# Mixing RWKV's input once, q's latent on both partition halves, and another rule for picking a bank

## What was changed

Three things are changed. RWKV's input is mixed once: ScalarE copies the turned input shifted by one column and scaled by 1 - mix, VectorE adds the input times mix from the bank (new job `mix`, which now frees the bank), and k, v and r take one product each with the loaded weights; the two scaled weight sets that GpSimd made are gone, and the first column's carry is copied one unit ahead. The latent of q fills all 128 partitions, its 64 rows twice; of a q unit's rope products the raw one uses rows 0 to 63 and the swapped one rows 64 to 127. The latent of k and v lies in a tile of its own, rows 0 to 31 for the first half of the tokens and 32 to 63 for the second, and the weights are stored twice to match. Last, `place` sorts free banks by where in the list their reader stands, not by when they were last written.

```diff
 RW = P + P // 2
-EARLY = dict(w_kv=KVR, w_q=QR, w_dec=P, w_vdec=P, w_qrope=G * RW, w_krope=G * RW, w_o=C)
+EARLY = dict(w_kv=KVR, w_q=2 * QR, w_dec=P, w_vdec=P, w_qrope=G * RW, w_krope=G * RW, w_o=C)
...
 def rwkv(u):
     name = f"rwkv_{u}"
-    tasks = [(("ln", name), 0), (("turn", name), 6), (("rk", u), 8), (("rv", u), 9), (("scan", u), 12)]
+    tasks = [(("ln", name), 0), (("turn", name), 6), (("mix", name), 7), (("rk", u), 8), (("rv", u), 9), (("scan", u), 12)]
...
-    put(n, ("ternary_load",), ("mix_weights",))
+    put(n, ("ternary_load",), ("unmix",))
...
+def reader_of(job):
+    kind, *at = job
+    if kind == "turn" and at[0].startswith("rwkv"):
+        return ("mix", *at)
+    return (READ_BY[kind], *at)
+
...
         if job[0] in READ_BY:
-            oldest = sorted(open_, key=lambda b: last_use[b])
+            oldest = sorted(open_, key=lambda b: (read_at[reader_of(holds[b])] if holds[b] is not None and is_free(b) else last_use[b]))
             bank = next((b for b in oldest if is_free(b)), oldest[0])
             if not is_free(bank):
                 kind, *at = holds[bank]
-                reader = (READ_BY[kind], *at)
+                reader = reader_of(holds[bank])
                 if kind == "content":
                     emit(("content_high", *at))
...
+        read_at[job] = len(order)
         order.append(job)
         emitted.add(job)
...
-        w_kdec = w_early[0:KVR, EARLY_AT["w_dec"]]
-        w_vdec = w_early[0:KVR, EARLY_AT["w_vdec"]]
+        w_kdec, w_vdec = w_early[:, EARLY_AT["w_dec"]], w_early[:, EARLY_AT["w_vdec"]]
         g_col = consts[0:KVR, CONST_AT["g"]]
-        w_qrope = w_early[Q0:P, EARLY_AT["w_qrope"]]
+        w_qrope = w_early[:, EARLY_AT["w_qrope"]]
...
+        (kvT_pair,) = under(("kvT_pair", 2 * KVR, H))
...
-        qkvT = [sb(f"qkvT{k}", [P, H])[:] for k in range(2)]
+        qT = [sb(f"qT{k}", [P, H])[:] for k in range(2)]
+        kvT = [kvT_pair[k * KVR:(k + 1) * KVR, :] for k in range(2)]
...
             def latent_q(k):
                 read(pe, "turn", f"pro{k}")
                 ps = take("qT", k)
-                give(nc.tensor.matmul(ps[Q0:P, :], w_q, xT[k], start=True, stop=True), "qT", k)
+                give(nc.tensor.matmul(ps[:, :], w_q, xT[k], start=True, stop=True), "qT", k)
...
             def content(k, x_):
-                rows = slice(Q0, P) if x_ == 0 else slice(0, KVR)
                 read(pe, "qT" if x_ == 0 else "kvT", k)
                 ps = take("content", k, x_)
-                w = w_qdec if x_ == 0 else w_kdec
-                give(nc.tensor.matmul(ps[:, :], w, qkvT[k][rows, :], start=True, stop=True), "content", k, x_)
+                w, src = (w_qdec, qT[k][Q0:P, :]) if x_ == 0 else (w_kdec[k * KVR:(k + 1) * KVR, :], kvT[k])
+                give(nc.tensor.matmul(ps[:, :], w, src, start=True, stop=True), "content", k, x_)
...
-                    ins = nc.tensor.matmul(ps[:, i * P:(i + 1) * P], qkvT[k][0:KVR, i * P:(i + 1) * P], w_vdec,
-                                           start=True, stop=True)
+                    ins = nc.tensor.matmul(ps[:, i * P:(i + 1) * P], kvT[k][:, i * P:(i + 1) * P],
+                                           w_vdec[k * KVR:(k + 1) * KVR, :], start=True, stop=True)
...
-                w, src = (w_qrope, qkvT[k][Q0:P, :]) if x_ == 0 else (w_krope, xT[k])
+                w, src = (w_qrope, qT[k]) if x_ == 0 else (w_krope, xT[k])
+                half = slice(0, P) if x_ == 1 else slice(0, Q0) if kind == "raw" else slice(Q0, P)
                 ps = take(kind, u)
                 start = g * RW + (P // 2 if kind == "swapped" else 0)
-                give(nc.tensor.matmul(ps[:, :], w[:, start:start + P], src, start=True, stop=True), kind, u)
+                give(nc.tensor.matmul(ps[:, :], w[half, start:start + P], src[half, :], start=True, stop=True), kind, u)
...
                 read(pe, "turn", f"rwkv_{u}")
-                pe.wait_ge(edge_moved, u + 1)
-                pe.wait_ge(mix_ready, 3)
+                pe.wait_ge(late_in, 16)
                 ps = take(name, u)
-                cols = slice(n * C, (n + 1) * C)
-                nc.tensor.matmul(ps[:, 0:W], w_own[:, cols], xw[u][:, 1:1 + W], start=True, stop=False)
-                give(nc.tensor.matmul(ps[:, 0:W], w_former[:, cols], xw[u][:, 0:W], start=False, stop=True), name, u)
+                give(nc.tensor.matmul(ps[:, 0:W], w_kvr[n], xw[u][:, 1:1 + W], start=True, stop=True), name, u)
...
                     u = int(name[-1])
-                    freed(nc.scalar.activation(xw[u][:, 1:1 + W], ps[:, 0:W], ACT.Copy), "turn", name)
+                    act.wait_ge(mix_ready, 1)
                     if u == 0:
-                        nc.scalar.activation(xw[0][:, 0:1], flag, ACT.Copy, scale=0.0).then_inc(edge_moved, 1)
+                        nc.scalar.activation(xw[0][:, 1:2], flag, ACT.Copy, scale=0.0)
                     else:
-                        last = xw[u - 1][:, widths[u - 1]:widths[u - 1] + 1]
-                        read(act, "turn", f"rwkv_{u - 1}")
-                        nc.scalar.activation(xw[u][:, 0:1], last, ACT.Copy,
-                                             scale=flag if u == 1 else 1.0).then_inc(edge_moved, 1)
+                        act.wait_ge(edge_moved, u)
+                        nc.scalar.activation(xw[u][:, 1:2], xw[u][:, 0:1], ACT.Copy, scale=unmix[:, 0:1])
+                    ins = nc.scalar.activation(xw[u][:, 2:1 + W], ps[:, 0:W - 1], ACT.Copy, scale=unmix[:, 0:1])
+                    if u + 1 < len(UNITS):
+                        ins = nc.scalar.activation(xw[u + 1][:, 0:1], ps[:, W - 1:W], ACT.Copy, scale=flag if u == 0 else 1.0)
+                    ins.then_inc(edge_moved, 1)
 
             def latent_q(k):
                 ps = full(act, "qT", k)
-                freed(nc.scalar.activation(qkvT[k][Q0:P, :], ps[Q0:P, :], ACT.Copy), "qT", k)
+                freed(nc.scalar.activation(qT[k], ps[:, :], ACT.Copy), "qT", k)
 
             def take_kv(k):
                 ps = full(act, "kvT", k)
-                freed(nc.scalar.activation(qkvT[k][0:KVR, :], ps[0:KVR, :], ACT.Copy, scale=g_col), "kvT", k)
+                freed(nc.scalar.activation(kvT[k], ps[0:KVR, :], ACT.Copy, scale=g_col), "kvT", k)
...
+            def mix(name):
+
+                u = int(name[-1])
+                W = widths[u]
+                dve.wait_ge(edge_moved, u + 1)
+                ps = full(dve, "turn", name)
+                freed(nc.vector.scalar_tensor_tensor(xw[u][:, 1:1 + W], ps[:, 0:W], mix_col, xw[u][:, 1:1 + W],
+                                                     ALU.mult, ALU.add), "turn", name)
...
-                pool.wait_ge(b_full, FIRST_STEP[G * NCHUNK // 2])
+            def set_unmix():
+
                 pool.wait_ge(late_in, 16)
                 nc.gpsimd.tensor_scalar(unmix[:], mix_col, -1.0, 1.0, ALU.mult, ALU.add).then_inc(mix_ready, 1)
-                pool.wait_ge(mix_ready, 1)
-                w = w_late[:, LATE_AT["wk"].start:LATE_AT["wr"].stop]
-                nc.gpsimd.tensor_scalar(w_own, w, mix_col, None, ALU.mult).then_inc(mix_ready, 1)
-                nc.gpsimd.tensor_scalar(w_former, w, unmix[:, 0:1], None, ALU.mult).then_inc(mix_ready, 1)
...
-    w_dec = np.concatenate([at_rows(k_dec, 0)[0:Q0], q_dec], 0)
-    early = np.concatenate([host(L0_attn_a_W_kv), host(L0_attn_a_W_q), w_dec, at_rows(host(L0_attn_a_W_vdec), 0),
-                            at_rows(rope_weights(host(L0_attn_a_W_qrope)), Q0), rope_weights(host(L0_attn_a_W_krope)),
+    twice = lambda a, axis: np.concatenate([a, a], axis)
+    w_dec = np.concatenate([twice(k_dec, 0), q_dec], 0)
+    early = np.concatenate([host(L0_attn_a_W_kv), twice(host(L0_attn_a_W_q), 1), w_dec, at_rows(twice(host(L0_attn_a_W_vdec), 0), 0),
+                            twice(rope_weights(host(L0_attn_a_W_qrope)), 0), rope_weights(host(L0_attn_a_W_krope)),
```

More of the change, by code:

```diff
@@ L258, in make_order @@
     order += [("gelu_table",)] + straight(ffn(2, 1)[:2]) + [("mlp", 2, 1), ("ffn_out", 2, 1), ("mlp", 1, 2), ("ffn_add", 2, 1)]
-    order += straight(rwkv(2)[:4]) + [("rr", 2), ("tanh", 2), ("ffn_out", 1, 2), *straight(rwkv(2)[4:5]), ("ratio", 2), ("ffn_add", 1, 2),
+    order += straight(rwkv(2)[:5]) + [("rr", 2), ("tanh", 2), ("ffn_out", 1, 2), *straight(rwkv(2)[5:6]), ("ratio", 2), ("ffn_add", 1, 2),
                                       ("store", 1)]
-    order += [("gelu_table", 2)] + straight(rwkv(2)[7:] + ffn(2, 2)) + [("store", 2)]
+    order += [("gelu_table", 2)] + straight(rwkv(2)[8:] + ffn(2, 2)) + [("store", 2)]
     spread = []
@@ L291, in place @@
     last_use = [-1] * NSHARED
-    order, emitted = [], set()
+    order, emitted, read_at = [], set(), {}
     def emit(job):
@@ L299, in is_free @@
         def is_free(b):
-            return holds[b] is None or (READ_BY[holds[b][0]], *holds[b][1:]) in emitted
+            return holds[b] is None or reader_of(holds[b]) in emitted
         if job[0] in READ_BY:
```

(21 more changed lines are left out.)

## The computation

```python
x = x + attn(ln(x))     # 16 heads, q from a latent of 64, k and v from a latent of 32, rope of 32, causal softmax
x = x + ffn(ln(x))      # 128 -> 512 -> 128, ternary weights, gelu
x = x + rwkv(ln(x))
x = x + ffn(ln(x))
...
q_c = x @ W_q                                  # latent of q
q_content, q_rope = q_c @ W_qdec, q_c @ W_qrope
q_rope = x_rope * cos + rotated(x_rope) * sin  # "raw" and "swapped" products
...
xs = pad(x, ((0, 0), (1, 0), (0, 0)))[:, :-1]  # rwkv: the token before
xm = x * time_mix + xs * (1.0 - time_mix)
k, v, r = xm @ Wk.T, xm @ Wv.T, xm @ Wr.T
k = exp(minimum(k, 60)); kv = k * v
rwkv = sigmoid(r) * (scan(kv) / scan(k))
return rwkv @ Wo.T
```

## Baseline

| | |
|---|---|
| median of 3 runs | 319.51 us |
| the profiled execution's own time | 322.71 us |
| its span, slowest core | 320.8 us |
| spans of the 8 cores | 315.7 to 320.8 us |
| TensorE matmul busy | 278.7 us, 87% |
| VectorE busy | 193.1 us, 60% |
| ScalarE busy | 149.8 us, 47% |
| GpSimd busy | 76.5 us, 24% |

### Its profile

How to read it: one execution, slowest core, us unless ns; L and a number is a source line. 1 busy time by engine, 2 the same in 40 slices (tenths; PEclk the granted TensorE clock), 3 DMA queues, 4 the chain that set the end, 5 groups by cost and what they waited for, 6 DMA issues and landing times. The chain is left out here.

```text
span 320.8 us, 5110 instructions; the slowest of 8 cores (315.7 to 320.8 us)
## 1 busy us (share of the span) xinstructions
PE 278.7 (87%) x1759; PEld 177.9 (55%) x1759; DVE 193.1 (60%) x589; ACT 149.8 (47%) x291; POOL 76.5 (24%) x76
## 2 busy tenths in 40 slices
PE   0899998978996899799998899896998988998886
PEld 0435544534554566565665657554666665556765
DVE  3128466756574897567787953968892965202370
ACT  2124544423332365453655573535566565754522
POOL 4317666643211310001249500100000002000030
PEclk9987999989587999899999999999999999999999
DMA  7943574776379588300100000000000000000000
GB/s 230 133 56 61 71 102 64 98 99 91 54 99 117 83 113 112 76 1 6 66 1 3 1 1 2 0 3 0 2 2 1 3 0 3 0 3 0 2 16 16
DMA packets 7977, 14.37 MB, mean 45 GB/s; under 512 B 1130, under 2 KB 2026, under 8 KB 7946
## 3 DMA queue, kind: packets, MB, share of 16 engines
q1 hardware_dynamic: 7104, 12.26, 25.6%
q0 software_dynamic: 272, 0.56, 1.3%
q10 hardware_dynamic: 576, 1.23, 1.2%
HBM read 4.22 MB, written 0.26 MB: 14 GB/s over the span
## 5 line engine op out<-in xcount | busy, mean ns | idle before, releaser
L907 ACT ACTIVATE probs<-b_ps 128x512 f32<-128x512 f32 (+1 forms) x160 | 86.5, 555 | 98.7 <-PE b_ps L681 57.0
L652 PE MATMUL a_ps<-k,q 121*128 121x512 f32 (+2 forms) x192 | 77.6, 431 | 11.8 <-DVE mx L1082 8.6
L1079 DVE CUSTOM_DVE_ANT_0 a_ps<-a_ps,future_strip 128x128 f32<-128x128 f32 (+3 forms) x128 | 62.2, 499 | 29.6 <-PE a_ps L652 27.9
L676 PE MATMUL b_ps<-q,k 123*128 123x256 f32 x320 | 72.2, 313 | 6.8 <-DMA q<-m_parts 5.3
L676 PEld LDWEIGHTS b_ps<-q,k 123*128 123x128 f32 x320 | 55.4, 198 | 20.2 <-issue 7.1
L1082 DVE TENSOR_REDUCE mx<-a_ps 128x1 f32<-128x512 f32 x64 | 44.0, 688 | 23.0 <-PE a_ps L652 22.0
L652 PEld LDWEIGHTS a_ps<-k,q 121*128 121x128 f32 x192 | 36.9, 200 | 36.8 <-DVE mx L1082 15.8
L700 PE MATMUL acc<-probs,v_all 128*32 128x256 f32 (+1 forms) x640 | 40.9, 370 | 0.0
L1235 POOL TENSOR_TENSOR rstd<-var_eps,half_neg 128x2 f32<-128x2 f32 (+1 forms) x10 | 8.3, 829 | 107.6 <-DVE var_eps L1011 107.5
L1251 POOL TENSOR_TENSOR rope<-rope_f,rope 128x512 fp32r<-128x512 f32 x14 | 17.9, 1277 | 40.3 <-ACT rope L885 40.3
L700 PEld LDWEIGHTS acc<-probs,v_all 128*32 128x32 f32 x640 | 16.5, 110 | 12.5 <-issue 0.7
(11 more groups left out here) (196 smaller groups left out, 357.7 us busy)
## 6 DMA issues: line engine op xcount, KB each, us to landing
q<-rope SPq DMA_DIRECT2D x12, 256.0 KB
q<-cont SPq DMA_DIRECT2D x24, 64.0 KB
k<-cont SPq DMA_DIRECT2D x24, 64.0 KB
k<-rope SPq DMA_DIRECT2D x6, 256.0 KB, 6.7
k<-probs SPq DMA_DIRECT2D x6, 256.0 KB, 5.7
table<-rope_table SPq DMA_DIRECT2D x2, 512.0 KB, 11.2
w_early<-early ACTq DMA_DIRECT2D x1, 832.0 KB, 7.6
xs<-x SPq DMA_DIRECT2D x2, 256.0 KB, 8.7
```

The lines of the kernel that those rows point to most:

```text
L652: nc.tensor.matmul(a_ps[n % A_RING][:, 0:wide], q_stack[i // HB][0:FLAG_ROW + 1, HG * g + h, i % HB * P:(i % HB + 1) * P], k_stack[kh][0:F ...
L676: ins = nc.tensor.matmul(ps[:, hh * Q:(hh + 1) * Q], k_stack[j // HB][0:NROW, h, j % HB * P:(j % HB + 1) * P], q_stack[c * Q // H][0:NROW, ...
L907: nc.scalar.activation(dst, src, ACT.Exp, scale=SCALE).then_inc(probs_ready, 1)
L1079: ins = nc.vector.tensor_tensor_reduce(ps, ps, future_strip[:, H - width:H], 1.0, NEVER, ALU.add, ALU.max, accum_out=dst)
```

## Timing with the edit

New time over old: 0.9919, so faster.

The changed kernel takes 317.68 us (median of 20 runs, 315.37 to 336.0) against 319.69 us for the kernel before, run beside it. The ratio is 0.9919, with a 95% interval of 0.9891 to 0.9948: 0.8% faster, some 2.0 to 2.6 us, where 6.3 us were forecast. The time is that of the slowest core, and that is not the typical one, so first the view of the cores, for the kernel before and then the changed one.

What follows compares the result with a forecast made beforehand. The prediction took TensorE as on the path in setup (busy 19.31 of 20 us) and nearly so in the middle (27.46 of 30). 319.5 - 4.5 - 2.5 + 0.5 = 313.0 us; it predicted 313.2 us, range 309.5 to 317.8.

Steps and rivals of the forecast that it cites:

- about 4.5 us: Setup, q's rope products: eight pairs overlap, each giving back about 0.9 us; 3.6 us plus a quarter of 3.6 gained.
- 2.5 us: Middle, RWKV's units 0 and 1: two and three products fewer, 3.1 us of TensorE work, counted as 2.5 us gained.
- 0.5 us more: Tail, ahead of the clamp: edge copy (0.2 us) and fused multiply-add (0.77 us) replace one 0.45 us product, a cost.
- zero: Choice of bank, whole kernel: moves waits by tenths of a us either way, counted as no gain.
- The other side: Rope products: halves don't overlap and the new bank order puts products behind late readers; about 320.5 us, no separate chance.

## Review

### Why the prediction was right in its direction and wrong in its size

The main cause of the measured 0.8%: RWKV's input is mixed once, so k, v and r take one product each where they took two. With that part alone put back the kernel took 320.09 us, the time of the kernel before, against 317.68 us with it; with either other part put back it took 316.12 and 317.07 us. The other two parts without this one gained nothing clear of noise (ratio 0.9976, 0.9944 to 1.0009). The gain lies in the attention stages that carry this work, 191.2 us from the first to the last copy of the outputs (a copy on ScalarE that ends each stage) instead of 195.2 us. Setup added 0.65 us (first copy at 86.35 us instead of 87.0). Of the 4.0 us, 1.7 us are the products of the first token unit in one stage (17.03 us against 18.72), 1.0 us those of the second unit (15.72 us against 16.70), and about 1.5 us are a 3.4 us spell at half clock near 218 us that seven of eight cores had with the folded weights and one of eight had after. Why the spell goes with the folded weights isn't settled: with the rope products put back one after the other it stood on four cores, and with matmuls on constants added in setup on three.

- **The step that failed: "about 4.5 us" for the overlap of q's rope products.** The forecast took 0.9 us for each of eight pairs and counted four of them in full, as lying where TensorE is busy for 19.31 of 20 us. The rate was right: a pair that overlaps takes 1.13 us instead of 1.98. The place was misread: on the core from which the 19.31 us were read the pairs start at 18.5, 30.6, 45.2, 60.7, 70.3, 82.1, 93.0 and 106.7 us, and only one lies whole between 20 and 40 us. The last three gave next to nothing on any core (3.68 us against 3.78, and 2.55 and 2.61 us as before). And what TensorE gained didn't reach the scores. With the products put back one after the other, the first exp of the scores ended no later (70.7 us against 71.0) and the kernel was not slower (316.12 us against 317.68).
- **Where that gain went.** Up to VectorE's first join of the maxima (a small operation ahead of each group's scores), at 54.65 us with the overlap and 54.5 without, nothing of it was left. From there to the second join the overlap saved 1.5 us (12.5 us against 13.9). Then the join itself took 1.10 us instead of 0.24, since it now began 0.2 us into an operation of GpSimd of 1.27 us, and the first exp ended 3.9 us behind the join's start instead of 2.25. Every join that began inside an operation of GpSimd, 176 in the traces of all eight kernels, ended 0.03 to 0.04 us after it. What the whole would gain without this meeting is not shown: no run moved GpSimd's operation away.
- **The step that was missing: TensorE's clock.** In the 5 us up to the end of the first exp TensorE was idle for 2.1 to 2.5 us instead of 1.4, and it fell to 1.2 GHz at 69 us instead of 75 and stayed there for 17 us on most cores instead of 10. From the first exp to the first copy this took 15.3 us instead of 13.4. Matmuls on constants in those idle places held 2.4 GHz and brought the 13.4 us back, and the changed kernel took 312.98 us instead of 317.68 (four runs; 3.0 us less by the median core over all runs). The same fill in the kernel before left its time where it was (ratio 1.0001), though its median core was 1.4 us shorter. With the fill the overlap is worth 1.3 to 1.5 us, a third of its term.
- **What agrees by luck.** With the fill in both kernels the median core goes from 315.5 to 308.85 us, 6.65 us in one execution each and 5.85 us over all runs, close to the 6.3 us forecast. The terms don't agree: the overlap gave 1.5 us of its 4.5, and 2.4 us at the first copy came with the bank rule and the new places of the latents, which had been put at nothing.
- **The mixing: "2.5 us" in the middle was the right size for the products.** The two units' stages gave 1.7 and 1.0 us, and one stage took 0.15 us more: 2.5 us in all. The spell near 218 us came on top, and 4.0 us were measured.
- **The tail: "0.5 us more" was 0.44 us, by other parts than those counted.** The step from the turn to the clamp takes 1.96 us instead of 1.71, only 0.25 us more, for the fused operation that reads a bank took 0.48 us, not the 0.77 us of the row it was priced from. The other 0.2 us of the tail were not traced.
- **The bank rule was put at "zero".** With the former rule alone put back the kernel took 317.07 us, so beside the overlap zero fits. But the rule saves time in setup: between the two joins 1.7 us beside the overlap (12.5 us against 14.15), and 1.8 us without it (13.9 us against 15.7 in the kernel before, where TensorE had waited 1.65 us for the reader of a maximum). Beside the overlap all of it was lost behind the second join; without the overlap it reached the first copy of the outputs, 2.45 us sooner than in the kernel before (84.55 us against 87.0).
- **The other side was not the one named.** The forecast's rival was that the halves might not overlap, as two products of 32 and 64 rows didn't. Those are serial then as now, but two of 64 and 64 overlap; the row didn't speak for them.
- **The slowest core.** The median of the cores fell by 4.65 us in the profiled executions and the slowest by 3.2 us, since single cores have further short spells of low clock (one has spells at 28 and at 219 us and is 4.7 us above the second longest). Whether the change makes these more frequent is open: the kernel before has spells of its own at 21 and 62 us on two cores.

### What to carry to other kernels

A busy share over 20 us says nothing of where single instructions lie: list the starts of all that a change touches before pricing them by a stretch. A high busy share says that an engine is near the path, not that it stays there. Work that comes sooner can meet another engine's work that it used to miss, as VectorE's join met GpSimd's operation here: compare the durations of small operations on the path, before and after. TensorE time freed next to a wait can lower its clock for longer than it saves, so read the granted clock of the stretch behind a change before the change is dropped or kept, and fill the new idle time to see what the change is worth. When the metric is the slowest of eight cores, judge a change of a few microseconds by the median core and by a ruler inside the kernel too, and by more than one execution.

### What the runs showed of the hardware

- TensorE stayed at 1.2 GHz from 69 to 86 us on core 0 of the changed kernel although its records cover 14.63 of the 15 us from 70 to 85.
- It fell there without any long gap: the two longest idle times in the 5 us before were 0.94 and 0.75 us, of 2.0 us of idle in all.
- Two products on rows 0 to 63 and 64 to 127 overlap almost wholly (1.13 us for four records, against 1.98), while one of 32 rows and one of 64 rows on disjoint rows ran one after the other (2.00 us from start to start at half clock, 1.05 us at full clock with the rope products one after the other). One pair of 64 and 64 rows at half clock took 3.68 us against 3.78 on every core; why it hardly overlapped is open.
- A VectorE operation over 128x16 fp32 that took 0.17 us by itself took 1.10 us when it began 0.2 us into a GpSimd operation of 1.27 us, 0.81 us when it began 0.5 us into it and 0.24 us when it began 0.2 us before its end. All 176 that began inside one ended 0.03 to 0.04 us after it.
- The scalar-tensor-tensor operation of VectorE over 128x256 fp32 took 0.48 us with one operand in a bank and 0.77 us with all of them in SBUF.
